# Layer 1 experts of a two-layer mixture: 128-row hidden chunks worked on in pairs, with a stacked tail and tokens turned by DMA

### What is the reference?

```python
def _L1_ffn_ref(x, router_w, w1, w2, w3):          # x: (16, 784, 64) tokens; 8 experts, hidden 682
    flat = x.reshape(-1, C)
    logits = flat @ router_w.T
    probs = jax.nn.softmax(logits, axis=-1)
    topk_probs, topk_idx = jax.lax.top_k(probs, 2)
    topk_probs = topk_probs / (jnp.sum(topk_probs, axis=-1, keepdims=True) + 1e-09)
    gates = jnp.einsum('nk,nke->ne', topk_probs, onehot)
    h1 = jnp.einsum('nc,ehc->neh', flat, w1)
    h3 = jnp.einsum('nc,ehc->neh', flat, w3)
    h = jax.nn.silu(h1) * h3
    y = jnp.einsum('neh,ech->nec', h, w2)
    out = jnp.einsum('ne,nec->nc', gates, y)
...
x = x + _L0_conv_ref(_ln_c(x), ...)                # two binary 3x3 convolutions with batch norms
t = _to_tokens(x)
t = t + _L0_ffn_ref(_ln_t(t), ...)                 # 16 experts, hidden 128, top 2
x = _from_tokens(t, x)
x = x + _L1_conv_ref(_ln_c(x), L1_conv_alpha, L1_conv_weight)
t = _to_tokens(x)
t = t + _L1_ffn_ref(_ln_t(t), L1_ffn_router_w, L1_ffn_w1, L1_ffn_w2, L1_ffn_w3)
x = _from_tokens(t, x)
```

### What was edited?

- Layer 1 gets functions of its own. The hidden units are cut into five chunks of 128 and a tail of 42. The tails of the two up projections share one block of 128 rows (`w1` at rows 0 to 41, `w3` at rows 64 to 105), so `up` has 11 blocks of two matmuls in place of 12.
- For `down`, the high part of the tail's product lies at rows 64 to 105 and its low part at rows 0 to 41 of one tile, with the weights in both places, so that chunk takes four matmuls in place of eight.
- The eight PSUM banks become one tensor. Chunks go in pairs (three "units" per tile), each operand in a `duo` of two banks, 1024 columns wide: one SiLU, one product and one high part for a unit. There are three duos for the two operands of successive units; the output alternates between banks 6 and 7.
- SiLU, high parts and products have an order of their own: on ScalarE `high(2)` of the tile before, `silu(0)`, `high(0)`, `silu(1)`, `output` of the tile before, `silu(2)`, `high(1)`.
- One weight scale for the layer and matrix replaces one per chunk and expert; it is found from all weights ahead of the scaling.
- Tokens are loaded with a transposing DMA into `XSW`, and the places in a DMA of their own, of one word per row; `front` and `tokens` are gone.

```diff
@@ -64,8 +64,22 @@
         self.eps_gate = eps_gate
 
 
+class WideLayer(Layer):
+
+
+    def __init__(self, *args):
+        super().__init__(*args)
+        self.units = 3
+        self.blocks = 2 * (self.K - 1) + 1
+        self.stk = self.blocks * 2 * P
+        self.res = self.K * C
+        self.tail = self.sizes[-1]
+        self.span = self.R * (self.K - 1)
+        self.gap = C
+
+
 L0 = Layer("ffn0", 16, 128, 256, 8, 128, 4, 3, (), 0.0)
-L1 = Layer("ffn1", 8, 682, 512, 4, 114, 1, 4, (1, 4), 1e-9)
+L1 = WideLayer("ffn1", 8, 682, 512, 4, 128, 1, 4, (1, 4), 1e-9)
 LAYERS = (L0, L1)
...
@@ -149,6 +167,11 @@
                     for b in range(RING)] for h in range(2))
         YGS = A[:, (2 + 2 * RING) * SMAX:(2 + 2 * RING) * SMAX + SLOTS * C].rearrange("p (n c) -> p n c", c=C)
         YG = {l.tag: [YGS[:, v * l.QS:(v + 1) * l.QS, :] for v in range(l.ring)] for l in LAYERS}
+        WIDE = 2 * L1.S
+        SILW = [B[:, u * WIDE:(u + 1) * WIDE] for u in range(2)]
+        HIDW = [B[:, (2 + p) * WIDE:(3 + p) * WIDE] for p in range(L1.units)]
+        HHW, HLOW = ([A[:, (h * L1.units + p) * WIDE // 2:(h * L1.units + p + 1) * WIDE // 2].bitcast(F16) for p in range(L1.units)]
+                     for h in range(2))
         identb = FB[:, 0:P // 2].bitcast(BF16)
         LATER = 4
 
...
@@ -171,7 +194,9 @@
 
         NORMED = [WSTK[:, u * 2 * GROUP * P:(u + 1) * 2 * GROUP * P].bitcast(F32) for u in range(2)]
 
-        ps = [ctx.enter_context(nc.psum_tensor(f"bank{i}", [P, 512], F32)) for i in range(8)]
+        PSB = ctx.enter_context(nc.psum_tensor("bank", [P, 8 * 512], F32))
+        ps = [PSB[:, i * 512:(i + 1) * 512] for i in range(8)]
+        duo = [PSB[:, i * 1024:(i + 1) * 1024] for i in range(3)]
...
@@ -194,7 +219,7 @@
 
         def down_out(l, v):
 
-            return ps[5 + v % 2][:, 0:l.QS * P].rearrange("p (q h c) -> p q h c", h=2, c=C)
+            return ps[(5 if l is L0 else 6) + v % 2][:, 0:l.QS * P].rearrange("p (q h c) -> p q h c", h=2, c=C)
...
+        def unit_event(i, p):
+
+            return L0.tiles * L0.K + i * L1.units + p + 1
+
+        def unit_lows(i, p):
+
+            return L0.tiles * L0.K + i * L1.units + p + 1
+
+        def pool_lows(i, p):
+
+            return 2 * i + (1 if p == 0 else 2)
+
+        def low_wide(eng, i, p, part):
+            l = L1
+            if part == "tail":
+                out, s = slice(0, l.tail), slice(l.gap, l.gap + l.tail)
+                cols = slice(l.S, 2 * l.S)
+                high, dst = HHW[p][s, cols], HHW[p][out, cols]
+            else:
+                s = slice(0, P)
+                cols = {"both": slice(0, 2 * l.S), "first": slice(0, l.S), "second": slice(l.S, 2 * l.S)}[part]
+                high, dst = HHW[p][s, cols], HLOW[p][s, cols]
+            eng.wait_ge(sem("hidden_high"), unit_event(i, p))
+            return eng.tensor_tensor(dst, HIDW[p][s, cols], high, ALU.subtract)
+
...
-                                         up_w[t][w][e, 0:whole, :].rearrange("(k r) c -> r k c", r=l.R))\
+                            sp.dma_start(natw()[:, e, w:l.blocks - 1:2, :],
+                                         up_w[t][w][e, 0:l.span, :].rearrange("(k r) c -> r k c", r=l.R))\
                                 .then_inc(sem(t + "_up_loaded"), 16)
-                        sp.dma_start(nat[0:l.sizes[-1], :, w, l.K - 1, :],
-                                     up_w[t][w][:, whole:l.hidden, :].rearrange("e r c -> r e c"))\
+                        sp.dma_start(natw()[w * l.gap:w * l.gap + l.tail, :, l.blocks - 1, :],
+                                     up_w[t][w][:, l.span:l.hidden, :].rearrange("e r c -> r e c"))\
                             .then_inc(sem(t + "_up_loaded"), 16)
...
                 def load_rows(place, v):
+                    if l is L1:
+                        sp.dma_start_transpose(XSW[v].rearrange("p (o s) -> p o s", o=1),
+                                               tokens_v[bass.ds(place * l.S, l.S), 0:2 * C]).then_inc(sem(f"{t}_loaded{v}"), 16)
+                        sp.dma_start(IDS[:, v * l.QS:(v + 1) * l.QS],
+                                     ids_v[bass.ds(place, 1), :, :, C:C + 1].rearrange("i p q w -> (i p) (q w)"),
+                                     allow_slow_non_contiguous=True).then_inc(sem(f"{t}_loaded{v}"), 16)
+                        return
                     sp.dma_start(RIN[t][v], rows_v[bass.ds(place, 1), :, :, :].rearrange("i p q w -> (i p) q w"))\
                         .then_inc(sem(f"{t}_loaded{v}"), 16)
...
@@ -411,14 +477,14 @@
                 def load(i, v):
                     place = find(i)
 
-                    sp.wait_ge(sem("front_done"), tile_event(l, i - l.ring + 1))
+                    if l is L0:
+                        sp.wait_ge(sem("front_done"), tile_event(l, i - l.ring + 1))
                     sp.wait_ge(sem("route_taken"), tile_event(l, i - l.ring + 1))
                     sp.wait_ge(sem("y_ready"), tile_event(l, i - l.ring + 1))
                     settle(sp)
                     load_rows(place, v)
...
+                def wide_tile(i, v):
+
+                    if not isinstance(i, int) or i >= 1:
+                        low_wide(pool, i - 1, 2, "first").then_inc(sem("pool_low"), 1)
+                    if not isinstance(i, int) or i >= 2:
+                        scatter(i - 2, (v - 2) % l.ring, 0)
+                    low_wide(pool, i, 0, "second").then_inc(sem("pool_low"), 1)
+                    if not isinstance(i, int) or i >= 2:
+                        scatter(i - 2, (v - 2) % l.ring, 1)
+
+                one = tile if l is L0 else wide_tile
                 for v in range(l.ring):
-                    tile(v, v)
+                    one(v, v)
                 with pool.Fori(1, l.turns) as turn:
                     for v in range(l.ring):
-                        tile(turn * l.ring + v, v)
+                        one(turn * l.ring + v, v)
                 for i in range(l.turns * l.ring, l.tiles):
-                    tile(i, i % l.ring)
+                    one(i, i % l.ring)
+                if l is L1:
+                    low_wide(pool, l.tiles - 1, 2, "first").then_inc(sem("pool_low"), 1)
+                    scatter(l.tiles - 2, (l.tiles - 2) % l.ring, 0)
                 for part in range(1, parts):
                     scatter(l.tiles - 2, (l.tiles - 2) % l.ring, part)
...
+            def wide_experts():
+                l = L1
+                t = l.tag
+                places = {(0, 0): 0, (0, 1): 1, (1, 0): 2, (1, 1): 0, (2, 0): 1, (2, 1): 2}
+
+                def chunks(p, w):
+
+                    if p < 2:
+                        return [2 * (2 * p) + w, 2 * (2 * p + 1) + w]
+                    return [8, 10] if w == 0 else [9]
+
+                def up(i, v, p, w, e):
+
+                    if (p, w) == (0, 0):
+                        pe.wait_ge(sem(f"{t}_loaded{v}"), loads(l, i, v))
+                        after(pe, "hidden", unit_event(i, -2))
+                    elif p == 0 or (p, w) == (1, 0):
+                        pe.wait_ge(sem("hidden"), unit_event(i, -1))
+                    elif (p, w) == (2, 0):
+                        pe.wait_ge(sem("hidden"), unit_event(i, 0))
+                    else:
+                        pe.wait_ge(sem("silu"), unit_event(i, p - 1))
+                    for h, n in enumerate(chunks(p, w)):
+                        for part in range(2):
+                            m = pe.matmul(duo[places[p, w]][:, h * l.S:(h + 1) * l.S],
+                                          WSTK[:, bass.ds(e * l.stk + (2 * n + part) * P, P)],
+                                          XSW[v], start=(part == 0), stop=(part == 1))
+                    m.then_inc(sem(f"up{w}"), 1)
+
+                def down(i, v, p):
+
+                    if p == 0:
+                        after(pe, "y_ready", tile_event(l, i - 1))
+                    pe.wait_ge(sem("hidden_low"), unit_lows(i, p))
+                    if p != 1:
+                        pe.wait_ge(sem("pool_low"), pool_lows(i, p))
+                    for h in range(2):
+                        k = 2 * p + h
+                        last = k == l.K - 1
+                        r = l.gap + l.tail if last else P
+                        w = RB[t][v][0:r, k * C:(k + 1) * C].bitcast(F16)
+                        for q in range(l.QS):
+                            at = slice(h * l.S + q * P, h * l.S + (q + 1) * P)
+                            for part in ((HHW,) if last else (HHW, HLOW)):
+                                m = pe.matmul(ps[6 + v % 2][:, q * P:(q + 1) * P], part[p][0:r, at], w,
+                                              start=(k == 0 and q == 0 and part is HHW),
+                                              stop=last, skip_group_check=True)
+                    m.then_inc(sem("down_step"), 1)
+
+                def expert(i):
+                    return pe.value_load(EOT[0:1, bass.ds(i, 1)], min_val=0, max_val=l.E - 1)
+
```

(238 more changed lines are left out.)

48 lines of the change are left out of this document (42 added, 6 removed).

### Where does the old version spend its time?

One profiled execution on the slowest core, in us unless ns is written; L12 is line 12 of the kernel. 1 busy time (PEld: TensorE's weight loads), 2 busy tenths in 40 slices (PEclk: granted clock), 3 DMA queues, 4 the chain that ended last, 5 costly groups with the idle time before them and its releaser, 6 DMA issues.

```text
span 1628.9 us, 31021 instructions
## 1 busy us (share of the span) xinstructions
PE 1017.4 (62%) x7248; PEld 687.2 (42%) x7249; DVE 977.8 (60%) x1940; ACT 789.6 (48%) x1493; POOL 1058.6 (65%) x1061
## 2 busy tenths in 40 slices
PE   6685343110267777736955512208999999999975
PEld 1343232010144334415544411205777777777754
DVE  5667756630154444436755525506888888888865
ACT  2231222130265555530222213408999999999960
POOL 5000777777577777775247777874777777777774
PEclk9897556555565555558955555558999999999998
DMA  4000000310122222206000042111111111111108
GB/s 88 4 0 0 23 25 26 72 47 26 37 72 65 64 65 62 61 24 159 0 15 27 26 105 75 33 34 39 56 54 55 56 50 55 57 55 57 57 16 237
DMA packets 125554, 84.73 MB, mean 52 GB/s; under 512 B 50812, under 2 KB 110342, under 8 KB 125504
## 3 DMA queue, kind: packets, MB, share of 16 engines
q1 hardware_dynamic: 98320, 57.71, 13.7%
q0 software_dynamic: 26944, 25.97, 5.2%
q10 hardware_dynamic: 240, 0.44, 0.1%
HBM read 37.32 MB, written 33.33 MB: 43 GB/s over the span
## 4 chain that ended last, share of the span: by engine, by line
PE 39%; POOL 32%; issue 16%; DVE 5%; DMA 4%; SPq 2%; ACT 1%; POOLq 0%; DVEq 0%; ACTq 0%
POOL rows_ffn L516 25%; PE bank L804 18%; PE bank L820 9%; POOL y_ffn L539 7%; PE bank L678 5%; DMA y_ffn<-A,DIS 2%; SPq L444 1%; PE bank L793 1%; DMA B<-y_ffn 1%; PE bank L875 1%; PE bank L597 1%; PE bank L603 1%; PE bank L648 1%; PE bank L640 1%; PE bank L611 1%
## 5 line engine op out<-in xcount | busy, mean ns | idle before, releaser
L516 POOL DMA_INDIRECT rows_ffn<-ROWS,IDX x392 | 407.3, 1039 | 289.0 <-DVE IDX L1414 167.7
L539 POOL DMA_INDIRECT y_ffn<-A,DIS x450 | 446.2, 992 | 151.7 <-issue 114.8
L804 PE MATMUL bank<-XS,WSTK 128*114 128x512 f16 (+2 forms) x1796 | 462.2, 387 | 54.9 <-DVE A L1556 46.1
L1556 DVE SCALAR_TENSOR_TENSOR A<-bank,FB,A 114x512 f32<-114x512 f32 (+2 forms) x449 | 306.2, 682 | 201.5 <-ACT A L1066 104.1
L1066 ACT ACTIVATE A<-bank,FB 114x512 f32<-114x512 f32 (+2 forms) x449 | 284.4, 633 | 41.4 <-issue 15.4
L820 PE MATMUL bank<-FB,A 114*128 114x128 f16 (+2 forms) x3140 | 273.2, 230 | 6.1 <-DVE A L1545 4.9
L1074 ACT ACTIVATE A<-A 114x512 f16<-114x512 f32 (+2 forms) x449 | 256.3, 571 | 36.8 <-DVE A L1556 36.4
L804 PEld LDWEIGHTS bank<-XS,WSTK 128*114 (+2 forms) x1796 | 208.3, 126 | 147.8 <-issue 83.7
L820 PEld LDWEIGHTS bank<-FB,A 114*128 114x128 f16 (+2 forms) x3140 | 217.8, 102 | 76.2 <-issue 17.8
L211 DVE TENSOR_TENSOR A<-A 128x256 f16<-128x256 f32 (+2 forms) x337 | 202.3, 600 | 21.5 <-ACT A L1074 21.1
L793 PE MATMUL bank<-ident,RINS 128*128 128x128 f16 x450 | 63.7, 254 | 183.2 <-DMA RINS<-rows_ffn 150.5
(11 more groups left out here) (221 smaller groups left out, 1164.7 us busy)
## 6 DMA issues: line engine op xcount, KB each, us to landing
FB<-RES SPq DMA_DIRECT2D x56, 198.5 KB
RINS<-rows_ffn SPq DMA_DIRECT2D x113, 65.0 KB
RINS<-rows_ffn SPq DMA_DIRECT2D x56, 130.0 KB
y_ffn<-A,DIS POOLq DMA_INDIRECT x450, 2.2
rows_ffn<-ROWS,IDX POOLq DMA_INDIRECT x392, 2.2
A<-y_ffn SPq DMA_DIRECT2D x10, 512.0 KB, 7.3
B<-y_ffn SPq DMA_DIRECT2D x10, 512.0 KB, 7.2
FB<-RES SPq DMA_DIRECT2D x113, 33.5 KB
```

The lines of the kernel that those rows point to most:

```text
L516: pool.indirect_dma_start(scr[t], bass.IndirectOffsetOnAxis(ap=IDX[:, k, n:n + 1], axis=0), ROWS[:, n, :], None).then_inc(sem(f"{t}_dispat ...
L539: pool.indirect_dma_start(ybuf[t], bass.IndirectOffsetOnAxis(ap=DI[t][v][:, q:q + 1], axis=0), YG[t][v][:, q, :], None, bounds_check=TOPK ...
L804: m = pe.matmul(ps[1 + 2 * w + parity(u, k)][0:l.sizes[k], 0:l.S], WSTK[:, bass.ds(e * l.stk + ((w * l.K + k) * 2 + part) * l.R, l.sizes[k])],
L1556: dve.scalar_tensor_tensor(HID[c % RING][0:r, 0:l.S], ps[3 + b][0:r, 0:l.S], RB[t][v][0:r, l.K * C + l.K + k:l.K * C + l.K + k + 1], SIL[b ...
```

### What were the times without the change?

| | before |
|---|---|
| time, median of 3 runs | 1630.53 us (1629.77 to 1631.95) |
| span of the profiled execution | 1628.9 us |
| TensorE (PE) busy | 1017.4 us, 62% |
| VectorE (DVE) busy | 977.8 us, 60% |
| ScalarE (ACT) busy | 789.6 us, 48% |
| GpSimd (POOL) busy | 1058.6 us, 65% |

### What was predicted before the run?

A ring of ScalarE (4.36 us) and VectorE (4.54) bounds layer 1's experts: 8.9 us, plus 0.7 for hand-overs, less 0.6 overlap, 9.0 a tile. Against 8.29, 56 tiles lose some 39 us: 1668 us, range 1630 to 1705.

### Did it help?

New time over old: 1.035, so slower.

| | before | after |
|---|---|---|
| time, median | 1631.24 us (1629.77 to 1632.74, 4 runs) | 1689.16 us (1686.08 to 1689.74, 4 runs) |
| ratio to before, 95% interval | | 1.035 (1.0336 to 1.0365): slower |
| span of the profiled execution | 1628.9 us | 1687.0 us |
| PE / DVE / ACT / POOL busy | 1017.4 / 977.8 / 789.6 / 1058.6 us | 1001.7 / 1000.4 / 707.9 / 1090.3 us |

A forecast was written before the change was run, and what follows sets the result against it.

The forecast's parts named there:

- a ring longer than TensorE's old tile: Layer 1's experts: fixed order of ScalarE and VectorE closes a ring of 9.0 us a tile against 8.29.
- TensorE's savings: Layer 1's experts: a twelfth of the up and of the down matmuls and all transposes go away.
- The price of wide operations: Extrapolated to 1024 columns: SiLU 1.12 us, product 1.28 us, high part 1.06 us.
- The links of the ring: silu 0, hidden (product) 0, high 0, silu 1, hidden 1, join, hidden 2, high 2, next silu 0: 8.9 us before hand-overs.
- The preparation costs nothing: Weight preparation, ahead of layer 1's experts: it lies under GpSimd's dispatch and should cost nothing.
- 7.2 us a tile for TensorE: Layer 1's experts: TensorE could do a tile in about 7.2 us; kernel about 1575 us if no ring closes.

The follow-up runs named there:

- both reorderings together: Against the kernel after: SiLU and product of unit 1 moved earlier by order, and GpSimd's low part of unit 2 put behind its scatter; 1671.8 us, ratio 1.025.

### Why the kernel got slower, and what of the prediction held

**The main cause.** The experts of layer 1 went from being bound by TensorE to being bound by a serial ring of ScalarE and VectorE operations, stretched by a collision of VectorE and GpSimd; the ring and the collision each bring about half of the loss. A tile of 512 rows took 8.27 us before and 9.50 after; 55 intervals make 68 us, and 8.5 us come back ahead of the stage, so the span grew by 58 us (1628.9 to 1687.0). The ring is: VectorE's two low parts of the tile before, product of unit 0, ScalarE's high part of unit 0, SiLU of unit 1, VectorE's product of unit 1, join, product of unit 2. Each starts within 0.1 us of the end of the one before, and ScalarE stands idle for 2.13 us of a tile ahead of the first high part. Three runs show that it is this ring. With half of the SiLU of unit 1 left out the kernel took 1664.81 us against 1689.16, 0.43 us less a tile. With the same half left out of the SiLU of unit 2, which is no link, it took 1687.7. With two of TensorE's up matmuls a tile put back it took 1688.08. Opening one link of the ring by order alone (SiLU of unit 1 ahead of the high part of unit 0, the product of unit 1 ahead of the low part of unit 0) took ScalarE's waits for the products of units 0 and 1 from 112.4 us to none, but the kernel only to 1671.7 us, since a second ring, of 9.03 us, through TensorE and the low parts came next, and VectorE itself was busy 450.7 of 480 us.

**How much is the ring and how much the collision.** With GpSimd's low part of unit 2 moved behind two scatters, the kernel took 1668.02 us, and about half of its tiles took 8.85 us, with no collision on the ring. The usual tile took 8.29 us before the change and 9.48 after it. So the ring alone costs about 0.56 us a tile and the collision 0.63, by estimate some 31 and 35 us over 55 intervals. The other half of that kernel's tiles were longer, 9.18 us and more, late at product 2, as the trace shows, because TensorE waited for the part that GpSimd now does later; therefore the kernel gained 21 us and not 35.

**Direction and kind of mechanism: right.** The prediction said that the fixed order of ScalarE and VectorE with two-bank units closes a ring longer than TensorE's old tile, and that TensorE's savings would not be seen. It forecast 1668 us with a range of 1630 to 1705, and 1689 us were measured. That the two are so close is in part luck. By estimate the collision that it did not have costs 35 us; against that it made the ring 0.15 us a tile too long (8 us), and the work ahead of the stage shrank by 8.5 us. The ring alone would have made the kernel some 1654 us, 1.4% slower than before; a slowdown as clear as the measured 3.5% needed the collision.

**The price of wide operations: right.** Extrapolated from operations of 256 and 512 columns were 1.12 us for SiLU, 1.28 for the product and 1.06 for the high part at 1024 columns; the trace shows 1103, 1284 and 1057 ns.

**The links of the ring: this step was wrong for the kernel as it ran.** The prediction led the ring from product 2 through ScalarE (high 2 and silu 0) back to product 0. In the trace SiLU of unit 0 ends at 1301.13 us in a tile at 1300 us, and product 0 starts only at 1301.94, behind VectorE's own low parts of unit 1 and of the tail, which take 2.84 us there. These two operations were not in the sum at all. Undisturbed they take 1.95 us and would not have mattered: with the collision moved away, product 0 started 0.19 us after SiLU of unit 0, and the ring closed as predicted, in 8.85 us where the forecast had 9.0. With the collision the tiles took 9.50 us in the mean, and the missing 0.5 us times 55 are 27 us.

**The collision: not foreseen.** The low part of the tail handles 42 rows of 512 elements and took 1612 ns beside a GpSimd subtraction over SBUF. With that GpSimd operation moved behind two scatters it took 687 ns, and the kernel 1668.02 us, 21 us less. Each reordering moved a collision to another operation: with the two scatters first, to the places, 158 to 648 ns in the mean; with the ring opened by order, to the low part of unit 0, 692 to 1431 ns. The first of these cost nothing, as VectorE would have waited there for the high part of unit 0: the tiles with the long places, 8.85 us, were the short ones. The second lies on the path that sets the tile. The Trainium skill, page "SBUF — State Buffer", section "Who interferes with whom", says that a VectorE instruction with two SBUF inputs contends with a GpSimd instruction that reads SBUF, and that in a contention for these shared ports the one that is issued second is fully blocked. The trace agrees: the tail's low part ended 0.54 us after GpSimd's operation did, most of its 0.69 us undisturbed, and GpSimd's own low part of unit 0, which came 0.05 us behind VectorE's, took 1.65 us where the one that came first took 1.15.

**"The preparation costs nothing": a small miss.** The prediction took the time ahead of the stage as fixed. It shrank. GpSimd's last dispatch (an indirect DMA that writes sorted rows) started at 1099.13 us before and at 1091.26 after. Dispatches beside VectorE's long operations with two SBUF inputs take longer, and the kernel after has fewer of these operations. Two stretches of the kernel before, a reduction with one input and a product with two:

```profile
986.73 6.55 DVE L1479 TENSOR_REDUCE RINS<-B 114x96 f32<-114x6144 f32 x1 [36.49 <-DMA B<-in_L_ffn_w]
987.51 0.95 POOL L516 DMA_INDIRECT rows_ffn<-ROWS,IDX  x1 [0.30 <-issue]
...
994.84 6.56 DVE L1485 TENSOR_TENSOR B<-B,RINS 114x6144 f32<-114x6144 f32 x1
995.09 7.14 POOL L516 DMA_INDIRECT rows_ffn<-ROWS,IDX  x1 [0.30 <-issue]
```

Before, five dispatches were held up so (7.14, 3.91, 3.09, 3.89 and 3.35 us where 0.96 is usual, 16.6 us over it); after, with one weight scale per layer, only two (6.70 and 3.40 us, 8.2 us over it). The difference of 8.4 us is about the 7.9 us by which the dispatch ends earlier. No run took this part alone.

**TensorE's savings, and why they gave nothing.** The change takes two of 24 up matmuls, four of 48 down matmuls and the transposes away. That would have paid where TensorE is hardly ever idle, as before (busy 430.6 of 435 us). The prediction's 7.2 us a tile for TensorE is shown by no run; in the kernel after it is busy 399.0 of 480 us, which is 7.9 us of each 9.50. In the new stage it waits 51.3 us in 480 ahead of its up matmuls alone, 41.1 of them for SiLU. The loads by a transposing DMA cost nothing to be seen either: in that stretch no wait of the four compute engines ends with a DMA. With two up matmuls a tile put back the kernel took 1688.08 us, as without them.

### What carries over to other kernels?

Before operations are merged into wider ones, write down the order of each engine for one tile and look for closed chains through them: a wide operation saves its fixed cost once, but every link then waits for a whole wide operation, and the sum round the ring, with the engine's own operations between two links, is the least the tile can take. Ask also of a collision whether it lies on the chain: one that falls into a wait costs nothing. Put two-input SBUF operations of VectorE and SBUF work of GpSimd, indirect DMAs among it, where they do not meet, and look again after every reordering, since the meeting moves. The means of a whole stage can mislead here; the times of single tiles, set beside the operation that is blamed, show whether it is to blame.

### What did the runs show of the hardware that was not expected?

- A two-input SBUF operation of VectorE and a GpSimd subtraction over SBUF exclude each other: 687 ns alone, 1612 ns met, for 42 rows of 512. Products that read one input from PSUM did not suffer: 1284 ns for 1024 columns throughout.
- The time that GpSimd spends on an indirect DMA is held up by such an operation as well: 7.14 us beside a product of 6.56 us, 0.95 us beside a reduction of 6.55 us.
- Even an operation with one input of four words a partition (the places) took 0.93 to 1.13 us in most tiles where it met GpSimd's low part (both reorderings together, mean 1043 ns), against 158 ns.
